# A routed expert stage: tiles transposed by the DMA, and two neighbouring tiles' layers in turn

## What was changed

The rows of a tile come to SBUF already transposed, by a DMA from the SP queue, and one VectorE copy moves them on to the buffer that the matmuls read. The identity transposes, their PSUM buffer and their copies are gone. TensorE's order is now: chunks 0 and 1 of the first layer of tile g, chunk 0 of the second layer of tile p = g-1, chunks 2 and 3 of the first layer of g, chunks 1, 2 and 3 of the second layer of p. The silu and the split work on two chunks at a time; the high part is made by VectorE and no longer by ScalarE. A factor of the second bias term is folded into the first, so the product is one VectorE instruction and not two. Each row carries one gate weight (GpSimd rewrites it between a token's two scatters), loaded by a small DMA. Each of the four indirect DMAs of a tile has its own semaphore. An expert has at least two tiles.

```diff
+            def load(at, g):
+                after(sp, s_tc, g)
+                sp.dma_start(opener[:], io["routed"][bass.ds(at, 1), 0:2]).then_inc(s_rows, 16)
+                sp.dma_start_transpose(columns[:].rearrange("p a c f -> p (a c) f"), io["routed"][bass.ds(at, FT), 0:2 * D]).then_inc(s_rows, 16)
...
             def hidden(e, p, m):
                 if m == 0:
-                    pe.wait_ge(s_tc, 4 * g + 4)
-                pe.wait_ge(s_t3, 4 * g + max(m - 1, 0))
-                pe.wait_ge(s_t1, 4 * g + max(m - 1, 0))
+                    pe.wait_ge(s_tc, XT_PARTS if p is None else XT_PARTS * p + 2 * XT_PARTS)
+                if p is not None:
+                    pe.wait_ge(s_p, KC * p + KC + m - 1)
...
             def result(e, g, m):
                 if m == 0:
-                    pe.wait_ge(s_yb, 2 * g)
-                pe.wait_ge(s_lo, 4 * g + (m + 1))
+                    after(pe, s_y, g)
+                if m % 2 == 0:
+                    pe.wait_ge(s_lo, 2 * g + m // 2 + 1)
...
+                if m % 2:
+                    last.then_inc(s_r, 1)
+
+            def body(e, p, before):
...
+                hidden(e, p, 0)
+                hidden(e, p, 1)
+                if p is not None:
+                    result(before, p, 0)
+                hidden(e, p, 2)
+                hidden(e, p, 3)
+                if p is not None:
+                    for m in range(1, KC):
+                        result(before, p, m)
...
         def _(dve):
+            def copy_columns(g):
+                dve.wait_ge(s_rows, 32 * g + 32)
+                after(dve, s_h, KC * g)
+                nc.vector.tensor_copy(xt[:], columns[:].bitcast(F16)).then_inc(s_tc, 1)
+
+            def product(e, g, m):
+                dve.wait_ge(s_t1, KC * g + m + 1)
+                nc.vector.scalar_tensor_tensor(t3[m // 2][:, m % 2, :], p_h[:, m % 2, 1, :], kept["b13"][:, 1, e, m:m + 1], t1[m][:],
+                                               ALU.add, ALU.mult).then_inc(s_p, 1)
+
+            def split(e, g, p, q):
+                dve.wait_ge(s_silu, 2 * g + q + 1)
+                if p is not None:
+                    dve.wait_ge(s_r, 2 * p + q + 1)
+                nc.vector.tensor_scalar(h[0][:, 2 * q:2 * q + 2, :], hf[q][:], kept["h_scale"][:, e:e + 1], None, ALU.mult)
+                dve.drain()
+                nc.vector.scalar_tensor_tensor(h[1][:, 2 * q:2 * q + 2, :], hf[q][:], kept["h_scale"][:, e:e + 1], h[0][:, 2 * q:2 * q + 2, :],
                                                ALU.mult, ALU.subtract).then_inc(s_lo, 1)
...
+            def take_result(e, g):
+                dve.wait_ge(s_r, 2 * g + 2)
+                after(dve, s_yw, NB * g)
+                nc.vector.scalar_tensor_tensor(y[:], p_y[:], kept["undo2"][:, e:e + 1],
+                                               kept["b2_rows"][:, e, None, :].to_broadcast([P, NB, D]), ALU.mult, ALU.add).then_inc(s_y, 1)
+
+            def body(e, p, before):
+                g = 0 if p is None else p + 1
+                product(e, g, 0)
+                product(e, g, 1)
+                split(e, g, p, 0)
+                product(e, g, 2)
+                copy_columns(g + 1)
+                product(e, g, 3)
+                if p is not None:
+                    take_result(before, p)
+                split(e, g, p, 1)
```

In the attention stage, ahead of the second scatter of a batch:

```diff
             def scatter(b, j):
 
+                if j:
+                    words = rows[b % 3][:, :, 2 * D:ROW]
+                    pool.wait_ge(s_scat[b % 3], 128 * (b // 3) + 64)
+                    nc.gpsimd.tensor_copy(words[:, :, M_GATE:M_GATE + 2].bitcast(F32)[:, :, 0],
+                                          words[:, :, M_SECOND:M_SECOND + 2].bitcast(F32)[:, :, 0])
+                    pool.drain()
```

More of the change, by code:

```diff
@@ L33 @@
 NB = FT // P
+MIN_TILES = 2
+FILL = MIN_TILES * FT
+FILL_ROWS = 512
+FILLS = FILL // FILL_ROWS
 KC = HID // P
 TOKENS = B * S
-REGION = TOKENS + FT
-META = 8
-M_TOKEN, M_GATES, M_FIRST = 0, 2, 6
+REGION = TOKENS + FILL
+META = 6
+M_TOKEN, M_GATE, M_SECOND = 0, 2, 4
+USED = 4
 ROW = 2 * D + META
@@ L156, in stored_expert @@
     return (i - 1) // 2 if i % 2 and 0 <= (i - 1) // 2 < NE else None
-T_COUNT, T_FIRST, T_FILL = range(3)
+T_COUNT, T_FIRST, T_FILL, T_LAST = range(4)
 def fill(nc, sp, io, kept, e, s_fill):
     at = sp.value_load(kept["table"][0:1, T_FILL, e:e + 1], min_val=e * REGION, max_val=e * REGION + TOKENS)
-    sp.dma_start(io["routed"][bass.ds(at, FT), :].rearrange("(p b) r -> p b r", p=P), kept["fill_rows"][:]).then_inc(s_fill, 16)
+    for part in range(FILLS):
+        sp.dma_start(io["routed"][bass.ds(at + part * FILL_ROWS, FILL_ROWS), :].rearrange("(p b) r -> p b r", p=P), kept["fill_rows"][:]).then_inc(s_fill, 16)
 def build_setup(nc, io, keep):
@@ L683, in place @@
                 nc.gpsimd.tensor_copy(words[:, :, M_TOKEN:M_TOKEN + 2].bitcast(I32)[:, :, 0], keep["token"][:])
-                nc.gpsimd.tensor_copy(gate_words[:, :, 0], gw[0][:])
-                nc.gpsimd.tensor_copy(gate_words[:, :, 1], gw[1][:])
-                nc.gpsimd.tensor_copy(words[:, :, M_FIRST:M_FIRST + 2].bitcast(F32)[:, :, 0], first[0][:])
+                nc.gpsimd.tensor_copy(words[:, :, M_GATE:M_GATE + 2].bitcast(F32)[:, :, 0], gw[0][:])
+                nc.gpsimd.tensor_copy(words[:, :, M_SECOND:M_SECOND + 2].bitcast(F32)[:, :, 0], gw[1][:])
                 pool.drain()
@@ L1110, in expert_scales, with over_parts @@
                 nc.vector.tensor_scalar(keep["h_scale"][:], keep["h_scale"][:], W_TOP, None, ALU.mult)
+                def over_parts(x):
+                    return x[:, :, None].to_broadcast([P, NE, KC])
+                nc.vector.tensor_tensor(keep["undo"][:], keep["undo13"][:, 0, :], keep["undo13"][:, 1, :], ALU.mult)
+                nc.vector.tensor_tensor(keep["b13"][:, 0], keep["b13"][:, 0], over_parts(keep["undo13"][:, 1, :]), ALU.mult)
+                nc.vector.reciprocal(keep["redo3"][:], keep["undo13"][:, 1, :])
+                dve.drain()
+                nc.vector.tensor_tensor(keep["b13"][:, 1], keep["b13"][:, 1], over_parts(keep["redo3"]), ALU.mult)
             for b in range(LEAD_BATCHES):
@@ L1384, in build_experts @@
         w = [kept["w_first"]] + [[sb(f"w_{n}{e}", [P, N_MATS, MAT], F16) for n in ("hi", "lo")] for e in range(1, NE)]
[L1385 to L1393, removed]
+        columns, opener = sb("columns", [P, 2, NC, FT], U16), sb("opener", [1, 2], U16)
+        words = sb("words", [P, NB, USED], U16)
+        tokens, tick = sb("tokens", [P, NB, 2], U16), sb("tick", [P, NB + 1])
+        xt = sb("xt_parts", [P, 2, NC, FT], F16)
+        t1 = [sb(f"t1_{m}", [P, FT]) for m in range(KC)]
+        t3 = [sb(f"t3_{q}", [P, 2, FT]) for q in range(2)]
+        hf = [sb(f"hf_{q}", [P, 2, FT]) for q in range(2)]
         h = [sb(f"h_{n}", [P, KC, FT], F16) for n in ("hi", "lo")]
@@ L1397, in build_experts, with load_count, load_first, load_last @@
         p_h = pb("p_h", [P, 2, 2, FT])
-        p_y = pb("p_y", [P, 2, 2, D])
-        p_t = pb("p_t", [P, 2, NC, FT], F16)
+        p_y = pb("p_y", [P, NB, D])
         s_w = [sem(f"s_w{e}") for e in range(NE)]
[L1402 to L1405, removed]
+        s_fill, s_rows, s_words, s_tc = sem("s_fill"), sem("s_rows"), sem("s_words"), sem("s_tc")
+        s_h, s_t1, s_p, s_silu, s_lo = (sem(n) for n in ("s_h13", "s_t1", "s_prod", "s_silu", "s_hlo"))
+        s_r, s_y, s_yw, s_tick = sem("s_result"), sem("s_y"), sem("s_yw"), sem("s_tick")
+        s_sc = [sem(f"s_ysc{b}") for b in range(NB)]
         block = ctx.enter_context(nc.Block())
         MAX_TILES = TOKENS // FT
+        assert KC == 4
+        XT_PARTS = 1
+        def load_count(eng, e):
+            return eng.value_load(kept["table"][0:1, T_COUNT, e:e + 1], min_val=MIN_TILES, max_val=MAX_TILES)
+        def load_first(eng, e):
+            return eng.value_load(kept["table"][0:1, T_FIRST, e:e + 1], min_val=MIN_TILES * e, max_val=MAX_TILES * e)
+        def load_last(eng, e):
+            return eng.value_load(kept["table"][0:1, T_LAST, e:e + 1], min_val=MIN_TILES * (e + 1) - 1, max_val=MAX_TILES * (e + 1) - 1)
         def tiles(eng, body):
             for e in range(NE):
[L1412 to L1415, removed]
+                body(e, load_last(eng, e - 1) if e else None, e - 1)
+                count, first = load_count(eng, e), load_first(eng, e)
+                with eng.Fori(0, count - 1) as j:
+                    body(e, first + j, e)
+            return load_last(eng, NE - 1)
         @block.sync
@@ L1421, in weights @@
                     sp.dma_start(w[e][part][:], io["w_split"][e, part].rearrange("p (k c) -> p k c", k=N_MATS)).then_inc(s_w[e], 16)
[L1423 to L1427, removed]
+            def load(at, g):
+                after(sp, s_tc, g)
+                sp.dma_start(opener[:], io["routed"][bass.ds(at, 1), 0:2]).then_inc(s_rows, 16)
```

(176 more changed lines are left out.)

24 lines of the change are left out of this document (10 added, 14 removed).

## The program it belongs to

```
x = x + attention(layernorm(x))            # 16 heads, band of at most 60 to each side
X = layernorm(x)
gating = softmax(X @ Wg + bg)              # 8 experts
top2   = argsort(gating)[..., -2:]
h      = silu((X @ W1[e] + b1[e]) * (X @ W3[e] + b3[e]))     # 256 -> 512
out_e  = h @ W2[e] + b2[e]                                    # 512 -> 256
x = x + (sum over top2 of gating * out_e) @ Wf + bf
```

## Where the time went without the edit

| | |
|---|---|
| median of 3 runs | 1589.97 us (1583.86 to 1606.86) |
| the profiled execution's own time | 1597.27 us |
| its span in the trace | 1595.5 us |
| TensorE matmul busy | 1350.7 us, 85% |
| VectorE busy | 1019.9 us, 64% |
| ScalarE busy | 914.0 us, 57% |
| GpSimd busy | 744.7 us, 47% |
| TensorE busy in 1100 to 1300 us | 199.76 of 200 us, granted clock 1.00 |
| VectorE busy in 1100 to 1300 us | 139.57 of 200 us |
| ScalarE busy in 1100 to 1300 us | 131.60 of 200 us |
| TensorE busy in 915 to 960 us | 3.77 of 45 us |
| load of one tile's rows, issue to landing | 520.0 KB, 3.7 us |

### One profiled run, no edit

The page is one execution under the profiler, slowest core; times in us unless marked ns, Lnnn a source line. Parts: engine busy times, 40 slices in busy tenths (PEclk is TensorE's granted clock), DMA queues, the critical chain, the costliest instruction groups (busy, mean ns, idle before and its releaser), DMA issues. The chain is left out here.

```text
span 1595.5 us, 44444 instructions
## 1 busy us (share of the span) xinstructions
PE 1350.7 (85%) x17368; PEld 830.9 (52%) x17368; DVE 1019.9 (64%) x2063; ACT 914.0 (57%) x1403; POOL 744.7 (47%) x977
## 2 busy tenths in 40 slices
PE   6667888888888888798688608999999999999997
PEld 5534455445545445454454404656656566565664
DVE  4225667776766767767766424667677676776765
ACT  1344767655665556656345205776666666666665
POOL 2021325546575455755436661344454544535445
PEclk9867999998988889888776658999999999999999
DMA  6464453636555465543522223354343543534233
GB/s 129 150 154 130 115 158 101 190 105 182 144 139 156 103 169 150 156 119 96 160 74 88 94 81 107 53 123 109 61 103 58 123 101 67 115 49 72 49 68 46
DMA packets 148766, 177.40 MB, mean 111 GB/s; under 512 B 37488, under 2 KB 120944, under 8 KB 148608
## 3 DMA queue, kind: packets, MB, share of 16 engines
q1 hardware_dynamic: 107968, 118.77, 27.1%
q0 software_dynamic: 27456, 33.85, 12.3%
q10 hardware_dynamic: 13184, 22.56, 4.7%
HBM read 86.41 MB, written 91.05 MB: 111 GB/s over the span
## 5 line engine op out<-in xcount | busy, mean ns | idle before, releaser
L988 DVE TENSOR_REDUCE mx<-p_max 128x4 f32<-128x736 f32 (+1 forms) x256 | 219.2, 856 | 197.3 <-PE p_max L1228 189.8
L814 ACT ACTIVATE probs<-p_exp,unscale 128x736 f32<-128x736 f32 (+1 forms) x256 | 210.1, 821 | 209.0 <-PE p_exp L1228 206.5
L1599 POOL DMA_INDIRECT out<-yw,meta x148 | 239.7, 1620 | 37.4 <-issue 37.4
L85 POOL TENSOR_TENSOR tick<-tick 128x1 f32<-128x1 f32 x148 | 100.7, 680 | 318.9 <-ACT yw L1532 318.9
L1221 PE MATMUL p_max<-mask,ident_bf 64*64 64x368 bf16 (+1 forms) x1024 | 93.2, 354 | 99.9 <-DVE mx L988 99.0
L1517 ACT ACTIVATE t<-p_h,b,undo 128x512 f32<-128x512 f32 x148 | 114.8, 776 | 100.0 <-PE p_h L1468 97.6
L1573 DVE TENSOR_SCALAR t<-p_h,undo,b 128x512 f32<-128x512 f32 x148 | 119.5, 808 | 81.5 <-PE p_h L1468 81.5
L1566 DVE SCALAR_TENSOR_TENSOR h_lo<-hf,h_scale,h_hi 128x512 f16<-128x512 f32 x148 | 111.2, 751 | 70.8 <-ACT h_hi L1526 70.8
L1468 PE MATMUL p_h<-xt_hi,w_hi 128*128 128x512 f16 x496 | 147.5, 379 | 1.0 <-issue 0.5
L1468 PE MATMUL p_h<-xt_hi,w_lo 128*128 128x512 f16 x496 | 147.5, 379 | 0.0
L1468 PE MATMUL p_h<-xt_lo,w_hi 128*128 128x512 f16 x496 | 147.5, 379 | 0.0
(11 more groups left out here) (251 smaller groups left out, 2984.7 us busy)
## 6 DMA issues: line engine op xcount, KB each, us to landing
tile_rows<-routed SPq DMA_DIRECT2D x38, 520.0 KB, 3.7
qk_dram<-qk_hi SPq DMA_DIRECT2D x128, 128.0 KB
qs<-qk_dram SPq DMA_DIRECT2D x64, 192.0 KB, 4.6
ks<-qk_dram SPq DMA_DIRECT2D x64, 192.0 KB, 5.1
x_in<-in_x SPq DMA_DIRECT2D x16, 512.0 KB, 4.5
qk_dram<-qk_lo SPq DMA_DIRECT2D x64, 128.0 KB
w_mat<-in_W ACTq DMA_DIRECT2D x16, 512.0 KB, 5.4
out<-x_sb SPq DMA_DIRECT2D x16, 512.0 KB, 3.6
```

The source lines that it names most:

```text
L814: nc.scalar.activation(probs[r % 3][:, :, 0:hi - lo].rearrange("p (e s) w -> p e s w", e=2), p_exp[:, :, 0:2 * WIN].rearrange("p e (s w) - ...
L988: nc.vector.tensor_reduce(out=maxes, in_=p_max[:, :, 0:2 * WIN].rearrange("p e (s w) -> p e s w", s=2)[:, :, :, 0:hi - lo], axis=AX.X, op= ...
L1599: nc.gpsimd.indirect_dma_start(out=io["out"].rearrange("b s d -> (b s) d"), out_offset=bass.IndirectOffsetOnAxis(ap=meta[:, b, M_TOKEN:M_T ...
```

## Forecast, written ahead of the run

TensorE bounds the expert stage before; the change's waits close a loop through VectorE. About 30 us more over 37 tiles and about 4 for the longer entry, attention stage unmoved, led to 1625 us, range 1590 to 1690.

## Measured

Change in run time: +1.2%.

The changed kernel takes 1606.96 us (median of 13 runs, 1598.15 to 1611.46). The kernel before takes 1589.43 us beside it (13 runs). The ratio is 1.0117, 95% interval 1.0093 to 1.0141: slower by about 18 us, which is less than 2% and well clear of the measurement's uncertainty. The profiled execution took 1603.97 us, with a span of 1602.2 us.

The account below looks back on a forecast made before the run.

Parts of the forecast that it names:

- TensorE's floor of 15.5 us a tile: Expert stage: a tile takes about 16.5 us; the change takes about 1 us of transposes and gaps off TensorE, leaving 15.5.
- VectorE's first split starts 13.0 us into the tile: Expert stage: the split overwrites half of h, so waits for second-layer chunks 0 and 1 of tile g-1, 10.3 + 2.6 us.
- The split, product 2, the copy and the hand-over to TensorE: Expert stage, after the wait: split 2.0 to 2.7 us, product 0.8, copy 0.6 to 1.7, semaphores and drain 0.3.
- The attention stage should not move: Attention stage: no change in time, as the first scatters have long landed when the second ones start.
- the tile term: Expert stage: 16.7 to 18.5 us a tile, likeliest 17.3; 0.8 us more over 37 tiles is about 30 us.
- A longer entry into the expert stage, 4 us: Entry into the expert stage: two loads of the first tile and more scale work add about 4 us.
- the allowance for a transposing DMA of over 14 us: Expert stage: a transposing DMA needing more than some 14 us would lengthen every tile; the range's upper end partly allows for it.
- The strongest way to the other side: Expert stage: split and copy run in a fast mode, 15.6 us a tile holds, 37 tiles give back 33 us; about 1560 us.

## Afterwards

### Why the prediction was right, and which of its terms were off

The prediction was 1625 us, range 1590 to 1690, with "slower by over 2%" at 0.52. The kernel takes 1607 us: inside the range, slower as forecast, but by 1.17%, a little over half of the 2.2% that 1625 us meant.

**The main cause.** The changed kernel takes work off TensorE and doesn't profit, because its waits close a loop: TensorE finishes chunk 1 of the second layer of tile g-1, only then may VectorE split half of tile g into the one buffer `h`, behind that stand product 2 and the copy of the next columns, and on both waits TensorE's next tile. With chunk 1 done earlier on TensorE, and nothing else changed, a tile fell from 16.70 to 15.60 us and the kernel from 1607 to 1566.5 us. With products 2 and 3 and the copy ahead of the split on VectorE, and TensorE untouched, it fell to 15.60 us a tile and 1566.3 us as well. So the loop costs 40 us. It turns a gain of 34 us (36 x 0.94, from 16.54 to 15.60) into a loss of 6. Most of the other 12 us comes from the block ahead of the second scatter in the attention stage, where GpSimd waits for the first scatter, rewrites the gate word and drains: added alone to the kernel before, it cost 9.7 us (ratio 1.0061, 1.0039 to 1.0083; 7.3 by the medians). Left out of the changed kernel, it gave 7.5 us back by the medians, with intervals of the ratios that touch. The two ends of the expert stage make up 0.9 us, with 2.8 us gained on the way in and 3.7 us lost in filling, emptying and the last writes, each read from one pair of traces. The 1 to 3 us that are left over are within the spread of the runs.

**TensorE's floor of 15.5 us a tile:** right to 0.1 us. Both reordered kernels run at 15.60 us with TensorE busy 200 of 200 us.

**VectorE's first split starts 13.0 us into the tile, when chunks 0 and 1 of the second layer of the tile before are through:** right, it was 13.19 us.

**The split, product 2, the copy and the hand-over to TensorE take 3.7 to 5.5 us, likeliest 4.3:** the mechanism was right, the likeliest size was too large. From the start of the split to the next tile's first matmul it is 3.51 us: the split takes 2.03 us until the product starts (estimate 2.0 to 2.7), the product 0.66 us until the copy starts (0.8), the copy 0.68 (0.6 to 1.7) and the hand-over 0.14. A tile takes 16.70 us, the low end of the 16.7 to 18.5 that was given; the likeliest 17.3 made 30 us of what is 6. TensorE idles 0.93 us a tile, not 2. The estimate scaled instructions of half the size, some of them with a PSUM operand or a second source, and these run slower per element. On the same 1024 elements `h_hi` with one source takes 754 ns and `h_lo` with two takes 1285 ns, and the copy moves 2048 elements in 685 ns. The Trainium skill, page "VectorE: DVE Perf Modes", section "The perf-mode tier table (the rule you actually need)", gives 693 ns for a `tensor_copy` of 2048 bf16 elements in SBUF and a lower top rate for `tensor_tensor`, which has two sources. The trace agrees on the copy (685 ns, in f16), and its two-source `h_lo` was slower than the one-source `h_hi` as well.

**The attention stage should not move, since the first scatters have long landed:** wrong, and this is the step that failed. It put at nothing what measures 7.3 to 9.7 us, because it priced the wait alone. Ahead of the last batch's second scatter the first had not landed (1.52 us of waiting in the changed kernel), and after the copy the next scatter DMA starts only 1.45 us later, where the issue between two such DMAs takes 0.30. That makes about 4 us at the end of the stage; that the rest falls in the earlier batches is inferred. The missed term offset about a third of the 24 us by which the tile term was too large, and the 3.7 us at the end offset some more. That the sum came within 18 us is in part luck: with the attention stage unmoved, as it said, it would have been some 26 us off.

**A longer entry into the expert stage, 4 us:** from the store of the last batch to the first matmul it was 0.8 us longer, made up of other parts. The last scatter ended 3.6 us later, because of the block (4.0 us sooner with the block left out); the path from the last scatter to the first matmul became shorter by 2.8 us, since neither transposes nor copies out of PSUM stand in it. The transposing DMA is quick: the first, of 512 KB, was issued at 958.39 us and its copy started at 962.63, where the plain load of 520 KB took 3.7 us from issue to landing. The Trainium skill, page "Advanced Engine Details and Errata", section "X-Bar Transpose (TRN2)", says that transposing DMAs are as fast as regular ones; these 4.2 us agree to within half a microsecond. Of the 38 copies only this first one waited for its DMA, so the allowance for a transposing DMA of over 14 us was not needed.

**Not foreseen:** the end. With layers in turn, the first tile saves its second layer and the last one pays it alone, with a wait of 2.78 us for `y` and a granted clock of 0.68 in the 4 us after it, where some 15 matmuls at 0.21 in place of 0.11 us cost about 1.6 us. After the last indirect DMA starts, the span goes on for 6.2 us, against 3.5 before; why was not tested. All that the stage takes beyond its 36 steps is 3.7 us more than before by the two traces.

**The strongest way to the other side** (1560 us, if the loop closed before TensorE is through) did not come about in the changed kernel, but its number holds: with either reordering the loop does close in time, and the kernel takes 1566 us.

### What to carry to other kernels

When two tiles are worked in turn, follow each in-order queue through one period and ask for each instruction that waits late what stands behind it: here an instruction that could wait 6 us without harm held back two that could not. Moving those ahead of it, or its releaser earlier, was worth 40 us with no buffer added.

A small fix-up between two groups of DMAs on GpSimd is not priced by its wait alone: it comes 16 times, and at the last one the next DMA started 4.19 us after its forerunner in place of 1.27. Scale a VectorE instruction's time from one of the same number of sources and the same memory, not from its neighbour in the list.

### What the runs showed of the hardware

The transposing DMAs seem to move their data in small packets. Packets under 512 B, the page of the changed kernel (37488 of them before, at nearly the same bytes):

```profile
DMA packets 228514, 181.51 MB, mean 113 GB/s; under 512 B 135660, under 2 KB 199660, under 8 KB 228348
```

The 98172 more small packets fit 38 transposes of 512 KB in pieces of 256 B (77824) and 37 loads of 512 rows' words (18944), a reading worked out from the counts. The DMA share rose from 0.45 to 0.55 in 1100 to 1300 us, at 109 GB/s where it was 101, and no engine waited for a DMA from 1100 to 1500 us in the view of waits.

Near the end TensorE idled 2.78 us at a granted clock of 1.00, ran ten matmuls at the full pace, and then ran at half pace for 3.4 us (granted clock 0.52, the level of 1.2 GHz). Idle times of 0.93 us in each tile left it at 1.00 for the whole of 1100 to 1500 us.
